# Cross-attention kernel: split of the turned x in the period of its u, u in two banks, turned yn behind the scores

**Profiler page.** How to read it: one execution, slowest core, us unless ns; L and a number is a source line. 1 busy time by engine, 2 the same in 40 slices (tenths; PEclk the granted TensorE clock), 3 DMA queues, 4 the chain that set the end, 5 groups by cost and what they waited for, 6 DMA issues and landing times.

```text
span 258.0 us, 6558 instructions
## 1 busy us (share of the span) xinstructions
PE 246.3 (95%) x2046; PEld 239.0 (93%) x2046; DVE 215.9 (84%) x415; ACT 200.5 (78%) x566; POOL 194.4 (75%) x348
## 2 busy tenths in 40 slices
PE   7599889999999999999999999999999999999994
PEld 7587788999999999999999999999999999999883
DVE  3576987898899989999999999899999997765783
ACT  3665798778879878888888889788888888876740
POOL 1587896767756789989897988998889988744240
PEclk9999999999999999999999999999999999999999
DMA  6992367556558997989898988889897755561113
GB/s 172 328 276 62 116 170 229 165 154 176 143 184 245 269 309 250 277 261 284 266 274 248 263 274 256 274 254 255 273 282 234 241 185 207 191 186 43 42 38 127
DMA packets 61573, 54.73 MB, mean 212 GB/s; under 512 B 4705, under 2 KB 58721, under 8 KB 61538
## 3 DMA queue, kind: packets, MB, share of 16 engines
q1 hardware_dynamic: 61538, 54.30, 70.2%
HBM read 32.26 MB, written 22.02 MB: 210 GB/s over the span
## 4 chain that ended last, share of the span: by engine, by line
PE 63%; POOL 12%; DVE 8%; issue 7%; SPq 4%; DMA 3%; ACT 1%; POOLq 0%; DVEq 0%; ACTq 0%
PE bank_ac L1059 8%; PE bank_s L1024 8%; PE bank_y L1007 5%; PE bank_pT L923 4%; PE bank_y L1002 4%; PE bank_y L1003 4%; PE bank_u L993 4%; PE bank_u L988 4%; PE bank_u L989 4%; PE bank_f L964 4%; POOL rstd L381 4%; PE bank_f L976 4%; PE bank_f L963 4%; PE bank_cT L946 4%; POOL cn L394 3%
## 5 line engine op out<-in xcount | busy, mean ns | idle before, releaser
L394 POOL TENSOR_SCALAR cn<-raw,rstd,offset 128x128 f32<-128x128 f32 x128 | 56.5, 458 | 0.8
L381 POOL TENSOR_TENSOR rstd<-var_eps,minus_half 128x8 f32<-128x8 f32 (+2 forms) x37 | 54.3, 1467 | 2.9
L402 POOL TENSOR_TENSOR attn<-exps,inv_sum 128x512 f32<-128x512 f32 x31 | 32.3, 1043 | 20.4 <-DVE inv_sum L689 20.2
L528 ACT ACTIVATE exps<-bank_s,neg_max 128x128 f32<-128x128 f32 x128 | 45.4, 379 | 1.6 <-DVE neg_max L673 1.6
L542 ACT ACTIVATE yn<-y,offset,rstd 128x256 f32<-128x256 f32 x63 | 35.3, 629 | 2.0 <-POOL offset L385 2.0
L515 ACT ACTIVATE xn<-x_ring,offset,rstd 128x256 f32<-128x256 f32 x64 | 34.7, 598 | 2.4 <-POOL offset L385 2.4
L988 PE MATMUL bank_u<-xT_hi,m_hi 128*128 128x256 f32 x128 | 35.9, 303 | 0.1
L1059 PE MATMUL bank_ac<-attnT,cn 128*128 128x128 f32 x256 | 35.4, 281 | 0.4 <-ACT attnT L500 0.4
L410 POOL TENSOR_TENSOR xT_lo<-mixed,xT_hi 128x512 fp32r<-128x512 f32 x22 | 28.0, 1273 | 8.4 <-ACT xT_hi L491 7.6
L500 ACT ACTIVATE attnT<-bank_pT 128x512 f32<-128x512 f32 x32 | 19.1, 596 | 19.0 <-PE bank_pT L923 18.8
L989 PE MATMUL bank_u<-xT_hi,m_lo 128*128 128x256 f32 x128 | 33.2, 281 | 0.0
(11 more groups left out here) (152 smaller groups left out, 677.3 us busy)
## 6 DMA issues: line engine op xcount, KB each, us to landing
scratch<-turned SPq DMA_DIRECT2D x22, 512.0 KB, 3.8
mixed<-scratch SPq DMA_DIRECT2D x88, 128.0 KB, 3.3
x_ring<-in_x SPq DMA_DIRECT2D x32, 256.0 KB, 3.6
out<-result SPq DMA_DIRECT2D x31, 256.0 KB, 3.5
raw<-in_ctx SPq DMA_DIRECT2D x32, 128.0 KB, 3.5
raw<-in_fside SPq DMA_DIRECT2D x32, 128.0 KB, 3.6
scratch<-turned SPq DMA_DIRECT2D x8, 256.0 KB, 2.7
mixed<-scratch SPq DMA_DIRECT2D x32, 64.0 KB, 2.6
```

Source lines behind the costliest of these rows:

```text
L381: pool.tensor_tensor(rstd[:, r, cols], var_eps[:, w, cols], minus_half[:, cols], ALU.pow).then_inc(rstd_done, 1)
L394: last = pool.tensor_scalar(cn[:, p % CN_RING, a, b, :], raw[:, p % RAW_RING, a, b, :], rstd[:, r, i:i + 1], offset[:, r, i:i + 1], ALU.mu ...
L528: last = act.activation(exps[:, w, i, :], bank_s[:, i * P:(i + 1) * P], ACT.Exp, bias=neg_max[:, w, i:i + 1], accum_out=exp_sum[:, w, i:i ...
```

**Starting point.**

| what | value |
|---|---|
| measured time, median of 3 (lowest to highest) | 259.19 us (258.76 to 259.42) |
| the profiled execution's own time | 259.76 us |
| its span in the profile | 258.0 us |
| TensorE matmul busy | 246.3 us (95%) |
| VectorE busy | 215.9 us (84%) |
| ScalarE busy | 200.5 us (78%) |
| GpSimd busy | 194.4 us (75%) |
| TensorE busy of 20 us, from 20, 40, 60, 80, 100 us on | 17.90, 19.76, 19.98, 19.77, 20.00 us |
| TensorE busy of the last 18 us | 13.85 us |
| granted clock over the span | 0.999 |

**Computes.**

```python
def _cma(x1, x2, ...):                       # called with (x, ctx_512) and with (x, fside)
    x1n = _ln(x1, ln1_g, ln1_b)
    x2n = _ln(x2, ln2_g, ln2_b)
    q = x1n @ Wq + bq
    k = x2n @ Wk + bk
    v = x2n @ Wv + bv
    attn = softmax(einsum('bqe,bke->bqk', q, k) * scale, axis=-1)
    ctx = einsum('bqk,bke->bqe', attn, v)
    return ctx @ Wo + bo
output = out_a + out_v + text
residual = output
output = _ln(output, ln_g, ln_b) @ fc_W + fc_b
return output + residual
```

**Modification.** In the settled periods:

- ScalarE makes xT_hi of pair t+1 right behind attnT of period t (it was pair t+2 at the period's end), then xn, acT_hi, yT_hi and the exponentials. GpSimd makes xT_lo of pair t+1 behind the norm scalars and ahead of cn and attn.
- u of a turned pair has a half in each of two PSUM banks; the former bank of the x that TensorE turns is one of them. `transform` runs all eight high passes first, then the four low passes; it used to wait for the low part after four high passes.
- TensorE turns yn of pair t-3 between the scores and bank_ac, not that of pair t-2 at the period's end.
- VectorE makes the statistics of x behind the maxima, and yT_lo behind acT_lo. The last settled period is one later.

Outside of them the second step of the periods in which statistics and xn move one pair further ahead (periods 3, 4 and 6) goes to the period's end.

```diff
--- before.py
+++ after.py
@@ -154,8 +154,10 @@
         result = sb("result", [P, 2, 2, DT])
 
 
-        bank_xT, bank_cT, bank_s, bank_pT = pb("bank_xT"), pb("bank_cT"), pb("bank_s"), pb("bank_pT")
-        bank_ac, bank_u, bank_y, bank_f = pb("bank_ac"), pb("bank_u"), pb("bank_y"), pb("bank_f")
+        banks_xu = es.enter_context(nc.psum_tensor("banks_xu", [P, 2, 512], FP32))
+        bank_xT, bank_u = banks_xu[:, 0, :], banks_xu[:, 1, :]
+        bank_cT, bank_s, bank_pT = pb("bank_cT"), pb("bank_s"), pb("bank_pT")
+        bank_ac, bank_y, bank_f = pb("bank_ac"), pb("bank_y"), pb("bank_f")
 
 
         ident_made, consts_made, half_made = sem("ident_made"), sem("consts_made"), sem("half_made")
@@ -235,7 +237,7 @@
 
         def settled(t):
 
-            return SETTLED <= t < PAIRS - 2
+            return SETTLED <= t < PAIRS - 1
 
         def mixes(p):
 
@@ -424,15 +426,14 @@
                 scalars(chains[0], t)
                 if t == 1:
                     normalise_attn(t)
+                if x_turned(t + 1):
+                    x_low(t + 1)
                 if is_pair(t + 3):
                     normalise_c(t + 3)
                 if 2 <= t < PAIRS - 1:
                     normalise_attn(t)
                 for k in chains[1:]:
                     scalars(k, t)
-                if x_turned(t + 2):
-                    x_low(t + 2)
-
             run_periods(period, 2, 3)
 
         @block.scalar
@@ -532,7 +533,8 @@
             def take_uT(t, v):
                 act.wait_ge(u_done, t + 1 + 1)
                 wait_pairs(act, s_done, t + 1 - 1)
-                act.activation(flat(uT[:, v]), bank_u[:, :], ACT.Copy).then_inc(uT_ready, 1)
+                u = banks_xu[:, :, 0:2 * P] if x_turned(t + 1) else bank_u.rearrange("p (a n) -> p a n", a=2)
+                act.activation(uT[:, v].rearrange("p a b q -> p a (b q)"), u, ACT.Copy).then_inc(uT_ready, 1)
 
             def normalise_y(t):
                 w, r = t % 2, y_chain(t - 2) % RING
@@ -565,11 +567,20 @@
                     return
                 if settled(t):
                     take_attnT(t, v)
+                    x_high(t + 1)
+                    if is_pair(t + 3):
+                        normalise_x(t + 3)
+                    ac_high(t, v)
+                    yn_high(t, v)
+                    exponentials(t, w)
+                    take_uT(t, v)
+                    normalise_y(t)
+                    return
                 if is_pair(t - 3):
                     yn_high(t, v)
-                if 3 <= t < PAIRS - 1 and not settled(t):
+                if 3 <= t < PAIRS - 1:
                     take_attnT(t, v)
-                if is_pair(t + 1) and not x_turned(t + 1):
+                if is_pair(t + 1):
                     x_high(t + 1)
                 if t == -1:
                     make_m_hi()
@@ -581,9 +592,9 @@
                     make_o_hi()
                 if 0 <= t + 1 < TURNED_ON_PE:
                     take_cT(t, v)
-                for p in ahead(t, 2, XN_AHEAD):
-                    if is_pair(p) and not early:
-                        normalise_x(p)
+                leads = ahead(t, 2, XN_AHEAD)
+                if is_pair(leads[0]) and not early:
+                    normalise_x(leads[0])
                 if is_pair(t - 1):
                     ac_high(t, v)
                 if is_pair(t):
@@ -596,8 +607,8 @@
                     take_uT(t, v)
                 if is_pair(t - 2) and not t == 2:
                     normalise_y(t)
-                if x_turned(t + 2):
-                    x_high(t + 2)
+                for p in leads[1:]:
+                    normalise_x(p)
 
             run_periods(period, 3, 2, before={-2: make_q2T, -1: make_v2T})
 
@@ -801,14 +812,16 @@
                 if is_pair(t - 4):
                     add_result(t - 4)
                 if settled(t):
-                    turn_c(t + 2)
+                    if is_pair(t + 2):
+                        turn_c(t + 2)
                     find_maxima(t, w)
-                    yn_low(t, v)
+                    if is_pair(t + 5):
+                        x_stats(t + 5)
                     if x_turned(t + 3):
                         turn_x(t + 3)
                     ac_low(t, v)
+                    yn_low(t, v)
                     if is_pair(t + 5):
-                        x_stats(t + 5)
                         raw_stats(t + 5)
                     invert_sums(t, w)
                     add_y(t - 1)
@@ -835,13 +848,11 @@
                     x_stats(2)
                     raw_stats(2)
                 if t >= -1:
-                    for p in filter(is_pair, ahead(t, 4, X_STATS_AHEAD)):
-                        x_stats(p)
+                    x_stats(ahead(t, 4, X_STATS_AHEAD)[0])
                 if is_pair(t - 1):
                     ac_low(t, v)
                 if t >= -1:
-                    for p in filter(is_pair, ahead(t, 4, RAW_STATS_AHEAD)):
-                        raw_stats(p)
+                    raw_stats(ahead(t, 4, RAW_STATS_AHEAD)[0])
                 if TURNED_ON_PE <= t + 2 < PAIRS and t >= 1:
                     turn_c(t + 2)
                     if x_turned(t + 3):
@@ -852,6 +863,10 @@
                     turn_c(t + 2)
                 if is_pair(t - 1):
                     add_y(t - 1)
+                for p in ahead(t, 4, X_STATS_AHEAD)[1:]:
+                    x_stats(p)
+                for p in ahead(t, 4, RAW_STATS_AHEAD)[1:]:
+                    raw_stats(p)
 
             run_periods(period, 4, 4, before={-3: make_k2T, 0: scale_f, 1: fold_f})
 
@@ -933,7 +948,7 @@
                 elif p < PAIRS - 4:
                     pe.wait_ge(ylo_ready, p)
                 elif p == PAIRS - 4:
-                    pe.wait_ge(xlo_ready, PAIRS)
+                    pe.wait_ge(uT_ready, PAIRS)
                 elif p == PAIRS - 3:
                     pe.wait_ge(ylo_ready, PAIRS - 4)
                 elif p == PAIRS - 2:
@@ -982,15 +997,23 @@
             def transform(p, slot):
                 pe.wait_ge(xhi_ready, p + 1)
                 wait_pairs(pe, uT_ready, p)
+
+                def high(a):
+                    for k in range(KT):
+                        pe.matmul(u[a], m_hi[:, a, k, :], xT_hi[slot][:, k, :], start=(k == 0), stop=False)
+                        pe.matmul(u[a], m_lo[:, a, k, :], xT_hi[slot][:, k, :], start=False, stop=False)
+
+                u = ([banks_xu[:, a, 0:2 * P] for a in range(2)] if x_turned(p) else
+                     [bank_u[:, a * 2 * P:(a + 1) * 2 * P] for a in range(2)])
+                high(0)
+                if x_turned(p):
+                    high(1)
+                pe.wait_ge(xlo_ready, p + 1)
                 for a in range(2):
-                    u = bank_u[:, a * 2 * P:(a + 1) * 2 * P]
+                    if a == 1 and not x_turned(p):
+                        high(1)
                     for k in range(KT):
-                        pe.matmul(u, m_hi[:, a, k, :], xT_hi[slot][:, k, :], start=(k == 0), stop=False)
-                        pe.matmul(u, m_lo[:, a, k, :], xT_hi[slot][:, k, :], start=False, stop=False)
-                    if a == 0:
-                        pe.wait_ge(xlo_ready, p + 1)
-                    for k in range(KT):
-                        last = pe.matmul(u, m_hi[:, a, k, :], xT_lo[slot][:, k, :], start=False, stop=(k == KT - 1))
+                        last = pe.matmul(u[a], m_hi[:, a, k, :], xT_lo[slot][:, k, :], start=False, stop=(k == KT - 1))
                 last.then_inc(u_done, 1)
 
             def project(p, slot):
@@ -1052,6 +1075,8 @@
                     make_o(0)
                 if is_pair(t) and not is_last(t):
                     scores(t)
+                if settled(t) and t > SETTLED:
+                    turn_yn(t - 3, v)
                 if is_pair(t - 1):
                     pe.wait_ge(attnT_ready, t - 1 + 1)
                     wait_pairs(pe, aclo_ready, t - 1)
@@ -1079,7 +1104,7 @@
                     turn_yn(t - 2, w)
                 if is_pair(t - 3) and not is_last(t):
                     dense(t - 3, v)
-                if is_pair(t - 2) and not is_last(t) and not t == PAIRS and not t == PAIRS + 1:
+                if t == PAIRS - 2 or 2 <= t < SETTLED:
                     turn_yn(t - 2, w)
 
             run_periods(period, 3, 1, before={1: make_f_means_o})
```

**After the run.** Run time went up by 3.7%.

The changed kernel takes 268.68 us (268.42 to 268.84) against 259.31 us in the same job: ratio 1.0368, 95% interval 1.0344 to 1.0391. It is slower by 9.4 us.

What follows compares the result with a forecast made beforehand. TensorE was taken to bound the settled stretch at 6.96 us a period; waiting for xT_lo costs 1.5 to 3 us in 21 periods, less about 0.9 us gained, so about 1.1 us later: 260.3 us, range 256.6 to 263.2.

Steps and rivals of the forecast that it cites:

- TensorE bounds the settled stretch: Settled periods: scores of one pair follow those of the pair before after 6.96 us, with TensorE hardly idle.
- The moved yn is worth 0.06 us a period, since it covers attnT: Between scores and bank_ac: the turned yn covers the wait for attnT, cutting 0.95 to 0.89 us; 1.3 us over 21 periods.
- GpSimd no longer waits for a transfer: GpSimd before xT_lo: the later x_high takes it off the transfer that delayed it, 1.33 us idle.
- the 0.9 us credited to GpSimd and the lead steps together: Whole kernel: gain of about 0.9 us from the lead and the smoother GpSimd, set against 1.5 to 3 us of cost.
- The extra lead steps return about 0.5 us: Lead steps moved to period ends: they may return about 0.5 us, an estimate.
- xT_lo comes late, by the path from the scores through VectorE's work, y's statistics, the scalars and xT_lo: Settled period, before the low passes: this chain takes 10.3 us, TensorE gets there after 10.1, so TensorE waits.
- The loop closes over two periods, through `dense`, the turn of attn and the next scores: Settled periods: 14.1 us over two, 7.03 to 7.1 a period against 6.96, costing 1.5 to 3 us in 21 periods.

**Why the prediction was wrong.**

Slower was forecast and slower was measured, but by another path: 1.1 us were forecast, with 263.2 us as the upper bound of the time, and 9.4 us were measured. The main cause of the outcome: in the changed order the low part of the turned x, the low passes of u, project, y, the statistics of y, GpSimd's norm scalars and again the low part of the next turned x form a ring that must go round once in each period, since TensorE's wait for the low part also holds up project behind it. It needs 7.58 us; the kernel before needed 6.98 us, and the 17 periods between pair 10 and pair 27 cost 10.0 us more. With the split of x put back to the period's end, and nothing else, the kernel took 258.82 us. With the earlier split alone put into the kernel before it took 280.83 us (one execution).

Step by step:

- *TensorE bounds the settled stretch.* Right before the change, not behind it: there it idles 0.4 us before the low passes in each period. The forecast had it idle as well, but less.
- *The moved yn is worth 0.06 us a period, since it covers attnT.* Right for TensorE's own work: from pair 28 to pair 30, where no low pass waits any more, the scores follow each other after 6.88 us, in the kernel before after 6.95 and 6.97. In the settled stretch nothing of it arrived. There the ring sets 7.58 us; and with the split put back, where bank_ac (the mix of c by the attention) takes 0.89 us, the turn of attn takes 0.52 instead of 0.44 us, attn being ready only 0.05 us before it, and the period is 7.00 us.
- *GpSimd no longer waits for a transfer.* Right: ScalarE's wait for `mixed`, 5.4 us between 80 and 220 us before, is gone. It gave nothing that shows, as GpSimd waits 1.1 us a period for the statistics of y instead. Of the 0.9 us credited to GpSimd and the lead steps together, the 0.4 us for GpSimd come from no row.
- *The extra lead steps return about 0.5 us.* Too low. From the scores of pair 0 to those of pair 10 the kernel before took 74.55 us, the changed one 72.87 us and the one with the split put back 72.71 us: 1.7 us, and not due to the split. In periods 3, 4 and 6, whose second lead step was moved, the next scores follow after 7.32, 7.32 and 7.33 us instead of 7.82, 7.57 and 7.87, which is 1.3 of the 1.7 us. With the split alone in the kernel before, which leaves these steps where they were, it is 7.81, 7.56 and 7.88 us.
- *xT_lo comes late, by the path from the scores through VectorE's work, y's statistics, the scalars and xT_lo.* The last half of this path is the true one, and its stations were sized rightly (scalars and xT_lo 2.48 + 1.26 us forecast, 2.45 + 1.34 us measured). The first half was not: from the scores to the end of y's statistics 6.38 us were forecast and 7.36 measured (150.89 to 158.25 us), 0.81 of them VectorE's wait for bank_y.
- *The loop closes over two periods, through `dense`, the turn of attn and the next scores.* This is the step that failed. y's place was taken from VectorE's row of work, as if bank_y were always there. But TensorE goes through its work in the written order: when the low passes wait, project behind them waits, and with it y. So the loop closes within one period, at project. Rows of the kernel before could have shown it: sixteen passes of 0.12 us, y and its statistics with 0.72 and 0.71, the scalars with 2.48 and xT_lo with 1.26 come to 7.1 us, an estimate that leaves out every hand-over and is already above the 6.96 us of a period. The forecast set 14.1 us against two periods instead and came to 0.07 to 0.14 us a period; 0.62 were measured, 7.58 against 6.96, in the 18 periods from pair 10 to pair 28.

Two runs tell the loops apart. A spare statistics instruction of 0.62 us put into 18 periods behind the statistics of x, on the path of the forecast but outside the ring, left the time at 268.62 us. The same instruction between y and its statistics made it 277.21 us (one execution of each). And with the split alone in the kernel before, eight instead of four passes lie behind the wait: 0.47 us more were expected of the ring, and 8.04 us a period were measured against 7.58.

Moving project ahead of the low passes opened the ring, and the kernel took 262.70 us. It did not reach the 257 us expected of it; its trace shows project then waiting for acT_lo, in a ring of 7.14 us through `dense`, result and VectorE's row of work. This second ring is read from the trace, not shown by a run of its own. The 0.75 us that the changed kernel loses behind the scores of pair 30 are not the ring's. From there to the scores of pair 31 it takes 5.49 us instead of 4.72, with one turn of yn more (0.44 us) and a wait for uT, ScalarE's copy of u (0.29 us), and with the split put back it takes the same 5.49 us. What remains open is what holds the period at 7.00 us with the split put back; that attn comes just in time is read from the trace alone.

**What to carry to other kernels.**

When work moves nearer to its use in a software pipeline, look for the rings: follow each new wait through the engines' fixed orders, also through what merely stands *behind* the waiting instruction on the same engine, until it returns to itself; the time round, divided by the periods it spans, is a lower bound on the period, however idle the engines are. A lead of one period in one link doubles the time that a ring may take. A slack that pays for one instruction (0.62 us of VectorE for nothing) and not for the same one a few places on is the sign of such a ring.

**What the runs showed of the hardware.**

- GpSimd's power for rstd grows with its columns: 0.70 us for 128x2, 1.32 for 128x6, 1.65 for 128x8, while a sum or a product of 128x8 takes 0.20 us. By these numbers the six columns of x and c cost 0.95 us in the ring, although only those of y were waited for.
- On VectorE an instruction between two dependent ones cost less than its own spacing. The statistics of y, which need y, start 0.72 us after it, and 1.22 us after it with a third instruction between the two. That is 0.50 us more, while such an instruction elsewhere starts 0.61 to 0.62 us after the one ahead of it.
